# Mixture-of-experts results added into the output by accumulating indirect transfers

**Trace summary.** One profiled execution on the slowest core, in us unless ns is written; L12 is line 12 of the kernel. 1 busy time (PEld: TensorE's weight loads), 2 busy tenths in 40 slices (PEclk: granted clock), 3 DMA queues, 4 the chain that ended last, 5 costly groups with the idle time before them and its releaser, 6 DMA issues.

```text
span 2911.2 us, 62705 instructions
## 1 busy us (share of the span) xinstructions
PE 2480.0 (85%) x19692; PEld 1930.7 (66%) x19692; DVE 1634.7 (56%) x3896; ACT 1203.2 (41%) x2270; POOL 785.4 (27%) x1003
## 2 busy tenths in 40 slices
PE   3888999999999998999999999999976788888600
PEld 3856666666666666777777777777756777777500
DVE  2358778887877877666666666666642111111133
ACT  2223343344334333565666666566652323333200
POOL 1113223323333332222222222222211121211265
PEclk9669789898989988999999999999999989889855
DMA  6513112211311224244444444444333666766533
GB/s 117 143 18 46 28 28 44 41 28 33 52 28 28 48 37 113 63 115 114 113 105 105 105 105 105 108 107 110 96 110 124 217 225 211 232 208 208 162 110 96
DMA packets 267172, 297.50 MB, mean 102 GB/s; under 512 B 36156, under 2 KB 235304, under 8 KB 267112
## 3 DMA queue, kind: packets, MB, share of 16 engines
q1 hardware_dynamic: 248680, 264.80, 36.4%
q0 software_dynamic: 18432, 31.93, 3.8%
HBM read 236.04 MB, written 60.55 MB: 102 GB/s over the span
## 4 chain that ended last, share of the span: by engine, by line
PE 72%; issue 7%; DVE 7%; DMA 5%; POOL 3%; ACT 3%; SPq 2%; DVEq 0%; ACTq 0%; POOLq 0%
PE PS L1590 45%; PE PS L1734 7%; PE PS L1745 6%; DMA B2t<-in_L_ffn_b 4%; PE PS L1661 3%; PE PS L1711 3%; POOL pool L826 2%; DVE MX L1258 2%; PE PS L1784 1%; DVE rsi L1270 1%; PE PS L1622 1%; PE PS L1672 1%; ACT XE L988 1%; ACT pool L968 1%; DMA pool<-ybuf,ydst 1%
## 5 line engine op out<-in xcount | busy, mean ns | idle before, releaser
L1258 DVE TENSOR_REDUCE MX<-PS 108x2 f32<-108x648 f32 x576 | 460.6, 825 | 87.0 <-PE PS L1711 81.0
L968 ACT ACTIVATE pool<-PS 108x648 f32<-108x648 f32 x576 | 389.9, 711 | 217.1 <-PE PS L1734 178.6
L1590 PE MATMUL PS<-WB,big 128*128 128x192 f32 x2304 | 428.8, 343 | 2.6 <-ACT big L997 2.6
L1590 PE MATMUL PS<-XE,WF 128*128 128x256 f16 x2880 | 365.9, 281 | 56.9 <-ACT XE L988 46.6
L1590 PEld LDWEIGHTS PS<-WB,big 128*128 128x128 f32 x2304 | 397.9, 201 | 17.2 <-issue 10.0
L997 ACT ACTIVATE big<-PS,WF 128x256 f32<-128x256 f32 x576 | 241.5, 470 | 361.6 <-PE PS L1590 360.9
L1590 PEld LDWEIGHTS PS<-XE,WF 128*128 128x128 f16 x2880 | 277.2, 100 | 122.6 <-ACT big L997 40.8
L1402 DVE TENSOR_TENSOR big<-PS,B2t 128x384 f32<-128x384 f32 x96 | 53.5, 557 | 530.2 <-PE PS L1590 530.1
L826 POOL DMA_INDIRECT pool<-ybuf,ydst x192 | 193.7, 1009 | 481.7 <-DVE pool L1425 321.1
L814 POOL DMA_INDIRECT xbuf<-XH,DST x192 | 192.4, 1002 | 230.6 <-DVE DST L1340 169.1
L1270 DVE RECIPROCAL rsi<-rsi 128x324 f32<-128x324 f32 x96 | 209.1, 2178 | 3.3
(11 more groups left out here) (207 smaller groups left out, 4254.3 us busy)
## 6 DMA issues: line engine op xcount, KB each, us to landing
WF<-w1p SPq DMA_DIRECT2D x96, 771.0 KB, 4.7
WB<-in_L_ffn_W SPq DMA_DIRECT2D x96, 576.0 KB, 5.7
ximg<-in_x SPq DMA_DIRECT2D x96, 196.0 KB, 5.0
ximg<-in_x SPq DMA_DIRECT2D x96, 195.1 KB, 8.4
Xt<-xbuf SPq DMA_DIRECT2D x96, 192.0 KB, 2.5
ybuf<-big SPq DMA_DIRECT2D x96, 192.0 KB, 5.8
B2t<-in_L_ffn_b SPq DMA_DIRECT2D x96, 96.0 KB, 6.0
rbuf<-RP SPq DMA_DIRECT2D x32, 248.1 KB
```

The lines of the kernel that those rows point to most:

```text
L968: nc.scalar.activation(Pr[:, at:at + 2, :], pair(("st", p))[0:TP, :, 0:T], ACT.Exp, scale=SCALE2).then_inc(S["ex"], 1)
L1258: nc.vector.tensor_reduce(MX[:, qt, g, 64 * jj:64 * jj + 64:32], pair(("s", p))[0:TP, :, 0:T], AX.X, ALU.max).then_inc(S["mx"], 1)
L1590: last = nc.tensor.matmul(out_ap, lhsT, rhs, start=(i == 0), stop=(i == len(products) - 1))
```

**Old kernel.**

- time, median of 3 runs: 2925.34 us (2924.81 to 2934.8)
- profiled execution, its own time: 2913.08 us
- span of its records: 2911.2 us
- mean granted TensorE clock: 0.892
- busy: TensorE matmul: 2480.0 us, 85%
- busy: VectorE: 1634.7 us, 56%
- busy: ScalarE: 1203.2 us, 41%
- busy: GpSimd: 785.4 us, 27%
- DMA: 297.50 MB, mean 102 GB/s

**Computes.**

```python
x = x + (o @ proj_w.T + proj_b)
xn2 = _layernorm(x, norm2_w, norm2_b).reshape(-1, C)
logits = xn2 @ w_gate
top_vals, top_idx = jax.lax.top_k(logits, TOPK)          # TOPK = 2 of E = 8
gates = jax.nn.softmax(top_vals, axis=-1)
...
def body(acc, p):
    w1, bb1, w2, bb2, g = p
    h = jax.nn.gelu(xn2 @ w1 + bb1, approximate=False)   # 192 -> 768
    return (acc + g[:, None] * (h @ w2 + bb2), None)     # 768 -> 192
...
return x + moe_out.reshape(Bx, Nx, C)
h = h + _L0_ffn_ref(_layernorm(h, axis=-1), ...)
```

**Change tried.** The residual of each batch goes straight to `out`. A row of `xbuf` becomes 196 float32 words wide: its 192 words of data, the token's number in the output, its first expert, its second gate and the difference of the gates. `w1p` carries one more column, the expert's number, so that a tile picks each row's gate (`gm`). GpSimd multiplies the bias by the gate (`gb`), VectorE multiplies the tile's result by the gate and adds that (`yv`), and two accumulating indirect transfers of 128 rows each add it into `out` (`add`); each pair waits until the pair before has landed. Padding rows carry a number beyond the output and are skipped. `rbuf`, `ybuf` and the combining steps are gone. The step lists and banks of `ATTEND` and `BOTH` are in a new order.

```diff
-W1ROW = 2 * HID + NC
-RPN = NT * D + 12
+W1ROW = 2 * HID + NC + 1
+XROW = D + 4
...
             def keep(b):
                 sp.wait_ge(S["rr"], due("rr", b, 1))
                 apart(sp)
-                sp.wait_ge(S["pos2"], due("pos2", b, 1))
-                apart(sp)
-                sp.wait_ge(S["gt2"], due("gt2", b, 1))
-                apart(sp)
-                sp.dma_start(rbuf[number(b)], RP[:, :]).then_inc(S["keep"], 16)
+                sp.dma_start(out[number(b)].rearrange("(t p) d -> p t d", p=TP), R[:, :, :]).then_inc(S["keep"], 16)
...
             def load(m, i):
                 sp.wait_ge(S["o_full"], due("o_full", m - 1, i + 1))
                 apart(sp)
-                sp.wait_ge(S["y_done"], due("y_done", m - 1, i + 1))
+                sp.wait_ge(S["gb"], due("gb", m - 1, i + 1))
...
-            def y_store(m, i):
-                sp.wait_ge(S["y_done"], due("y_done", m, i + 1))
...
-            def fetch(m, p):
...
-            def store(m, p):
...
-            def gather(m, p, g):
...
-                for j in range(2 * NT):
-                    at = ydst[:, p, j:j + 1]
-                    nc.gpsimd.indirect_dma_start(YG[:, p, j, :], None, ybuf[g][:, :],
-                                                 bass.IndirectOffsetOnAxis(ap=at, axis=0)).then_inc(S[f"yg{p}"], 16)
+            def gb(m, i):
+                pool.wait_ge(S["gm"], due("gm", m, i + 1))
+                before = (m, i - 2) if i >= 2 else (m - 1, i + 1)
+                pool.wait_ge(S["y_done"], due("y_done", before[0], before[1] + 1))
                 apart(pool)
+                for s_ in range(2):
+                    last = nc.gpsimd.tensor_scalar(GB[:, i % 2, s_, :],
+                                                   B2t[:, i, :], grow[:, i, s_:s_ + 1], None, ALU.mult)
+                last.then_inc(S["gb"], 1)
+
+            def add(m, i):
+                pool.wait_ge(S["y_done"], due("y_done", m, i + 1))
+                if i:
+                    pool.wait_ge(S[f"ad{i - 1}"], due(f"ad{i - 1}", m, 32))
+                else:
+                    pool.wait_ge(S["ad2"], due("ad2", m - 1, 32))
+                apart(pool)
+                for s_ in range(2):
+                    nc.gpsimd.indirect_dma_start(
+                        rows_out, bass.IndirectOffsetOnAxis(ap=tokn[:, i, s_:s_ + 1], axis=0), Yt[:, i, s_, :], None,
+                        bounds_check=B * T - 1, oob_is_err=False, compute_op=ALU.add).then_inc(S[f"ad{i}"], 16)
...
             def yv(m, i):
                 dve.wait_ge(S["o_full"], due("o_full", m, i + 1))
-                dve.wait_ge(S[f"yo{i}"], due(f"yo{i}", m - 1, 16))
-                nc.vector.tensor_tensor(Yt[:, i, :, :], bank(("W2", i, 0))[:, 0:2 * D].rearrange("p (s d) -> p s d", s=2),
-                                        B2t[:, i:i + 1, :].to_broadcast([128, 2, D]), ALU.add).then_inc(S["y_done"], 1)
-
-            def index(m, p, g):
...
-            def combine(m, p):
...
+                dve.wait_ge(S["gb"], due("gb", m, i + 1))
+                dve.wait_ge(S[f"ad{i}"], due(f"ad{i}", m - 1, 32))
+                for s_ in range(2):
+                    last = nc.vector.scalar_tensor_tensor(Yt[:, i, s_, :], bank(("W2", i, 0))[:, D * s_:D * s_ + D],
+                                                          grow[:, i, s_:s_ + 1], GB[:, i % 2, s_, :], ALU.mult, ALU.add)
+                last.then_inc(S["y_done"], 1)
+
+            def gm(m, i):
+                dve.wait_ge(S[f"tin{i}"], due(f"tin{i}", m, 64))
+                dve.wait_ge(S[f"ad{i}"], due(f"ad{i}", m - 1, 32))
+                nc.vector.tensor_copy(tokn[:, i, :], XtR[:, i, :, D])
+                nc.vector.scalar_tensor_tensor(grow[:, i, :], XtR[:, i, :, D + 1], WF1[:, i, W1ROW - 1:W1ROW],
+                                               XtR[:, i, :, D + 3], ALU.is_equal, ALU.mult).then_inc(S["gs"], 1)
+                dve.wait_ge(S["gs"], due("gs", m, i + 1))
+                nc.vector.tensor_tensor(grow[:, i, :], grow[:, i, :], XtR[:, i, :, D + 2], ALU.add).then_inc(S["gm"], 1)
...
             def gt2(b):
...
+                nc.vector.tensor_copy(XR[:, :, D], token[:, :])
+                nc.vector.tensor_copy(XR[:, :, D + 1], rs[:, 1, :])
+                nc.vector.tensor_scalar(XR[:, :, D + 2], rs[:, 5, :], -0.5, 0.5, ALU.mult, ALU.add)
+                nc.vector.tensor_copy(XR[:, :, D + 3], rs[:, 5, :]).then_inc(S["gt2"], 1)
...
-            def tables(g):
+            def tables(g, attended):
...
+                dve.wait_ge(S["no"], due("no", attended, 3))
```

More of the change, by code:

```diff
@@ L43 @@
 TRASH = NG * E * CAP
-W1ROW = 2 * HID + NC
-RPN = NT * D + 12
+W1ROW = 2 * HID + NC + 1
+XROW = D + 4
+NOWHERE = 16384.0
 LAG = GR + 3
@@ L58 @@
 C_LE = C_I + NTL
-C_N = C_LE + E * E
+C_TOK = C_LE + E * E
+C_N = C_TOK + NT
 XIN = 6 * 16
@@ L74 @@
 EXPERT = dict(
-    tin0=64, tin1=64, tin2=64, yo0=16, yo1=16, yo2=16,
+    tin0=64, tin1=64, tin2=64, gm=PER_TURN, gs=PER_TURN, gb=PER_TURN, ad0=32, ad1=32, ad2=32,
     x_full=PER_TURN, w1=3 * PER_TURN, o_full=PER_TURN, x_evac=PER_TURN, gelu=3 * PER_TURN, y_done=PER_TURN)
-JOIN = dict(rc0=8, rc1=8, out0=8, out1=8, yg0=48, yg1=48, comb=6, idx=4)
-PER = FRONT | BACK | EXPERT | JOIN
-FROM_ZERO = ("scat", "yg0", "yg1")
+PER = FRONT | BACK | EXPERT
+FROM_ZERO = ("scat", "ad0", "ad1", "ad2")
 AHEAD = dict(
-    SP=("xin", "text", "keep", "tin0", "tin1", "tin2", "yo0", "yo1", "yo2", "rc0", "rc1", "out0", "out1"),
+    SP=("xin", "text", "keep", "tin0", "tin1", "tin2"),
     PE=("emb", "tr1", "qk1", "v1", "s1", "p1t", "pv1", "tr2", "qk2", "v2", "s", "mt", "st", "pv", "pj", "tr3", "gate",
@@ L85 @@
     DVE=("he", "var0", "n0", "tr1l", "rm", "m1", "rcp", "h1", "var1", "n1", "xf", "tr2l", "qkl", "fstep", "mx", "sums",
-         "inv", "no", "x1", "var3", "n3", "logit", "hot", "tin", "gt2", "pos2", "bstep", "y_done", "comb", "idx"),
-    POOL=("eps0", "is0", "rs", "eps1", "is1", "hb", "cx", "ch", "rr", "eps3", "is3", "xl"))
+         "inv", "no", "x1", "var3", "n3", "logit", "hot", "tin", "gt2", "pos2", "bstep", "y_done", "gs", "gm"),
+    POOL=("eps0", "is0", "rs", "eps1", "is1", "hb", "cx", "ch", "rr", "eps3", "is3", "xl", "gb"))
 class Plan:
@@ L189 @@
 IN_BACK = {"s", "mx", "mt", "nm", "st", "ex", "pv", "no", "cx", "ch"}
-IN_EXPERT = {"X", "xe", "W1", "ge", "W2", "yv", "ys", "ld"}
+IN_EXPERT = {"X", "xe", "W1", "ge", "W2", "yv", "ad", "ld", "gm", "gb"}
 def part(step):
@@ L264, in build_program @@
 def build_program(nc, x, txt, tok_w, tok_b, wq, wk, wv, n1w, n1b, qkv_w, qkv_b, proj_w, proj_b, n2w, n2b,
-                  w_gate, w1, b1, w2, b2, const, xbuf, ybuf, w1p, rbuf, qbd, out):
+                  w_gate, w1, b1, w2, b2, const, xbuf, w1p, qbd, out):
     with ExitStack() as ctx:
@@ L280, in build_program @@
         gateb = sb("gateb", [TP, E], F32)
-        b1s = sb("b1s", [128, E, NC], F32)
+        b1s = sb("b1s", [128, E, NC + 1], F32)
         tokb = sb("tokb", [TP, D], F32)
@@ L326, in build_program @@
         Pr = pool1[0:TP, :].rearrange("p (i t) -> p i t", t=T)
-        RC = pool1[0:TP, 0:2 * RPN].rearrange("p (r n) -> p r n", r=2)
-        YG = pool1[0:TP, 2 * RPN:2 * RPN + 12 * D].rearrange("p (r j d) -> p r j d", r=2, j=6)
-        ACC = pool1[0:TP, 2 * RPN + 12 * D:2 * RPN + 18 * D].rearrange("p (r t d) -> p r t d", r=2, t=NT)
         slot = [pool1[:, 768 * i:768 * (i + 1)] for i in range(7)]
@@ L338, in build_program @@
         XM = sb("XM", [128, 2, T], F32)
-        XH = sb("XH", [TP, NT, 2 * D], F16)
-        RP = sb("RP", [TP, RPN], F32)
-        R = RP[:, 0:NT * D].rearrange("p (t d) -> p t d", t=NT)
-        dstf = RP[:, NT * D:NT * D + 6]
-        GATE = RP[:, NT * D + 6:RPN].rearrange("p (k t) -> p k t", k=2)
+        XR = sb("XR", [TP, NT, XROW], F32)
+        XH = XR[:, :, 0:D].bitcast(F16)
+        R = sb("R", [TP, NT, D], F32)
+        dstf = sb("dstf", [TP, 6], F32)
+        token = sb("token", [TP, NT], F32)
         rt = sb("rt", [TP, 4, NT, E], F32)
@@ L356, in build_program @@
         B2t = sb("B2t", [128, 3, D], F32)
-        Xt = sb("Xt", [128, 3, 2, 2 * D], F16)
+        XtR = sb("XtR", [128, 3, 2, XROW], F32)
+        Xt = XtR[:, :, :, 0:D].bitcast(F16)
+        grow = sb("grow", [128, 3, 2], F32)
+        tokn = sb("tokn", [128, 3, 2], U32)
+        GB = sb("GB", [128, 2, 2, D], F32)
         XE = sb("XE", [128, 3, 3, TILE], F16)
@@ L369, in build_program @@
         sred = big[0:96, 5300:5316]
-        zrow = sb("zrow", [128, 2, 2 * D], F16)
-        past = sb("past", [TP, 6, E], F32)
-        past2 = sb("past2", [TP, 6, E], F32)
-        back6 = sb("back6", [TP, 6], F32)
-        shift = sb("shift", [TP, NG, E], F32)
-        ydst = sb("ydst", [TP, 2, 6], U32)
-        tb8 = sb("tb8", [TP, 6, E], F32)
-        tbj = sb("tbj", [TP, E, NJ], F32)
-        tbl = sb("tbl", [TP, E, E], F32)
+        zrow = sb("zrow", [128, 1, XROW], F32)
         tge = NB[:, :, :].rearrange("p t d -> p (t d)")[:, 0:NTL * (E + 1)].rearrange("p (n e) -> p n e", n=NTL)
```

(196 more changed lines are left out.)

**Forecast.** It took TensorE to be busy through the mixed and tile stages and nearly idle in the tail. 2925 - 161 (tail) + 8 (last adds) - 15 (lighter traffic) + 15 (mixed and attention) = 2772, stated as 2778 us, range 2745 to 2835.

**After the run.** The kernel now needs 6.9% less time.

| | before | after |
|---|---|---|
| time, median of 4 runs | 2930.07 us (2924.81 to 2944.35) | 2726.31 us (2723.07 to 2737.74) |
| profiled execution, its own time | 2913.08 us | 2737.74 us |
| span of its records | 2911.2 us | 2735.9 us |
| mean granted TensorE clock | 0.892 | 0.931 |
| busy: TensorE, VectorE, ScalarE, GpSimd | 2480, 1635, 1203, 785 us | 2434, 1616, 1163, 1043 us |

The ratio is 0.9307, 95% interval 0.9287 to 0.9328: 204 us less. The two profiled executions differ by 175 us only; the one of before was 17 us under its median, the one of after 11 us over its own. The traces tell where the time went, the medians how much it was.

What follows compares the result with a forecast made beforehand.

Steps and rivals of the forecast that it cites:

- The combining tail: From 2750 us to the end, behind the last tile: TensorE busy 1 of 161 us; the change deletes this, -161 us.
- the last adds: Behind the last tile: one scaling add and two accumulating transfers, issues of about 1.3 us each and a landing, +8 us together.
- one term of +15 us: Mixed stage and attention stage together: more GpSimd and VectorE work, in-order waits and a new step order cost 15 us.
- the gain of 15 us: Tile stage: lighter DMA traffic gives back a tenth to a fifth of TensorE's 6.5 us wait per turn, over 16 turns.
- The way to the other side: Tile stage: serial accumulating pairs of 13.5 us exceed 10.3 us per tile, costing 163 us, ending at 2941; chance of slower 0.03.

**Why the prediction was right in direction and too small.**

**The measured outcome.** The kernel went from 2930.07 to 2726.31 us, 204 us less. Two causes make up the gain. Leaving out only the combining behind the last tile, in the kernel before, gave 149 us. Taking only the new order of steps in the attention-only turns into the kernel before gave 68 us, and putting the old order back into the changed kernel cost 72 us. Together they are 217 us, 13 us more than the whole change gave. The traces put more than that on the cost side, 17.6 us on the mixed turns and 8.6 us on the adds at the end; the rest of the balance was not settled, and the median of the kernel before itself was between 2928 and 2932 us in three sets of runs.

**The combining tail: right in mechanism, its replacement priced too low.** The forecast took 161 us of almost idle TensorE off the end and put 8 us for the last adds back, 153 us net. In the traces 160.2 us followed TensorE's last product before and 14.6 us after, 145.6 us net. The two issues took 1.56 us each and not 1.3 us, and the last pair waited for the landing of the pair before it.

**The attention-only turns: here the prediction failed.** It put one term of +15 us on the mixed turns and attention alone together, and noted only that the step order was new everywhere. The mixed turns alone used up that term, so attention alone was priced at about nothing; the new order was worth -68 to -72 us there. With the old order put back the changed kernel took 2798.68 us, 21 us above the forecast and inside its range. Before, 14 such turns took 799.5 us at a granted clock of 0.88; with the new order alone 751.4 us at 0.95. The two levels of the clock are 1.2 and 2.4 GHz, so a mean of 0.88 is 24% of a 57.1 us turn at the lower one, 13.7 us, and 0.95 is 10% of 53.7 us, 5.4 us. Eight us less at half speed are worth up to 4 us per turn where TensorE bounds it; 3.4 us were measured. Apart from the clock the order matters little: turns in which both kernels were granted 0.97 took 53.5 us before and 52.8 us after. Busy time in such a turn of before:

```profile
834.20:887.70 53.50, 49.07 (x436) 34.50 (x428) 44.78 (x107) 22.33 (x46) 18.10 (x24) 0.97 0.24 38
```

The longest of the fourteen turns of before, with the same work at a clock of 0.77:

```profile
997.60:1060.70 63.10, 59.47 (x432) 41.29 (x428) 45.17 (x107) 22.40 (x47) 18.12 (x24) 0.77 0.22 33
```

And a turn of after at 0.97:

```profile
899.00:951.80 52.80, 49.36 (x432) 35.25 (x428) 45.95 (x110) 22.17 (x47) 18.14 (x25) 0.97 0.26 39
```

The profile of before had the sign: turns of one loop, with equal work, of 53.5 to 63.1 us, and a clock row that swung between 7 and 9 tenths. Had all 17 attention-only turns been as short as the shortest, 3.6 us below their mean, the kernel would have been some 60 us faster. A forecast could have said that a new order might move this clock either way. The likeliest case might have stayed, but the range, which ended at 2745 us, had to reach tens of us lower.

**Why the new order holds the clock is open.** The Trainium skill, "TensorE: Matmul & The Clock Gate", section "What's actually happening", says that the gate goes by how busy the engine has been recently. No run here shows that as the cause: the longest single wait of TensorE in these turns was 0.7 us, its busy share was 93% in the old order and 93% to 94% in the new. Ten extra products per turn, which raised the old order's share to 96%, left its clock at 0.88, far from 0.95, and the kernel 8 us slower; over whole executions they moved the mean clock only from 0.886 to 0.893. What kind of work stands where, and in which banks, was changed together and not separated.

**Tiles alone: the gain of 15 us did not come.** The forecast expected lighter DMA traffic to shorten a wait of 6.5 us for each turn's load. That was the length of the load on the chain of waits; TensorE itself waited 3.2 us per turn, 51.4 us in all. Traffic fell from 213 to 180 GB/s, but the wait rose to 55.8 us, and a turn went from 30.3 to 30.8 us. The load cannot start before the weight buffer is free, and that did not change. With plain writes in place of accumulating ones a turn was 30.3 us and the wait 49.1 us: by one trace each the addition costs 0.5 us per turn, which the medians (2726.31 us with it, 2728.92 us without) do not show.

**Mixed turns: right in size.** From batch to batch they took 70.65 us before and 71.4 us after, 12 us over 15 turns, and the whole stage grew by 17.6 us, where 15 us had been put. It grew as much with plain writes (1030.2 us in place of 1009.2 us, against 1026.8 us with accumulating ones), so the addition is not the cause; the new order and the new steps of these turns were not separated.

**The way to the other side: the mechanism was there, its size was not.** The forecast's rival was a serial pair of adds longer than the 10.3 us that a tile takes. The landing took a median of 7.0 us, and GpSimd waited 18 times for the landing of the pair before, 104 us in all, but it fitted: TensorE's turn grew by 0.5 us, 0.2 us per tile and not 3.2 us. The Trainium skill, "DMA: Bandwidth & Descriptors", section "Rules for kernel authors", says that an accumulating transfer must wait for the semaphore of an earlier one on the same bytes, because it reads its destination and writes it later. That is the wait which these 104 us show, and no run here tried the kernel without it.

**What to carry to other kernels.**

Where a profile shows turns of one loop with equal work and unequal times, with a granted clock that swings with them, part of the kernel's time hangs on the order of steps: price that as its own term, to either side, whenever a change comes with a new schedule. A tail in which the bounding engine is idle is worth its length less that of the chain that replaces it (here 160.2 less 14.6 us). Less DMA traffic gave nothing here, where a transfer starts late because its buffer is late; look at what releases the issue before pricing the bandwidth, and take the price from the engine's own waits, not from the length of a transfer on the chain.

**What was not expected of the hardware.**

- One order of the same products in a turn was granted 0.95 of TensorE's clock and another 0.86 to 0.88, in kernels with and without the rest of the change, at nearly the same busy share (93% to 94%, and 93%).
- Ten extra products per turn in the old order raised TensorE's busy share to 96% and left the granted clock of these turns at 0.88; over whole executions its median rose only from 0.886 to 0.893.
- An accumulating indirect transfer of 128 rows of 768 bytes took GpSimd 1.58 us to issue, a plain one of the same rows 1.00 us; beside the tile loads they landed in a median of 7.0 and 5.7 us. GpSimd's bias scaling took a mean of 1055 ns in the kernel with accumulating transfers and 765 ns in the one with plain writes. GpSimd's DMA queue, its other scatters included, counted 36864 packets with the addition and 18432 without, for the same 32.3 MB.
